# A reordered prologue: context loaded first, weight products between maxima, key and query work moved to GpSimd and ScalarE

**Profiler page.** One profiled execution on the slowest core, in us unless ns is written; L12 is line 12 of the kernel. 1 busy time (PEld: TensorE's weight loads), 2 busy tenths in 40 slices (PEclk: granted clock), 3 DMA queues, 4 the chain that ended last, 5 costly groups with the idle time before them and its releaser, 6 DMA issues.

```text
span 250.9 us, 3926 instructions; the slowest of 8 cores (246.2 to 250.9 us)
## 1 busy us (share of the span) xinstructions
PE 227.3 (91%) x1361; PEld 164.4 (66%) x1361; DVE 185.2 (74%) x455; ACT 143.7 (57%) x264; POOL 70.0 (28%) x75
## 2 busy tenths in 40 slices
PE   7398986699999999999999989989999999779994
PEld 2277655488786887768877778855458638354394
DVE  4096879488899799999998999946435763684554
ACT  2337574987798766878667968761543152252020
POOL 4141271243744232482424653700000000000200
PEclk9769999999999999999999999999999999999999
DMA  5999704000000000001900000003000000000000
GB/s 93 282 226 238 258 0 167 4 0 0 0 3 0 3 0 3 1 0 21 321 16 1 0 3 1 0 9 87 0 3 0 3 0 1 0 0 3 0 3 5
DMA packets 6819, 11.00 MB, mean 44 GB/s; under 512 B 752, under 2 KB 4496, under 8 KB 6544
## 3 DMA queue, kind: packets, MB, share of 16 engines
q1 hardware_dynamic: 6368, 10.11, 14.6%
q10 hardware_dynamic: 432, 0.64, 0.9%
HBM read 10.72 MB, written 0.03 MB: 43 GB/s over the span
## 4 chain that ended last, share of the span: by engine, by line
PE 55%; DVE 25%; ACT 8%; issue 5%; DMA 4%; POOL 2%; ACTq 0%; DVEq 0%
PE mx L462 18%; PE ps_o L462 16%; PE ps_s L462 12%; DVE probl L395 5%; PE setup L462 5%; DMA arena<-in_Wq 4%; DVE junk L1246 4%; ACT probh L995 2%; DVE Qh L418 1%; POOL probl L395 1%; ACT wvo L937 1%; DVE w2q L1176 1%; ACT prob L989 1%; DVE tern L1161 1%; DVE w2q L1184 1%
## 5 line engine op out<-in xcount | busy, mean ns | idle before, releaser
L395 POOL TENSOR_TENSOR probl<-prob,probh 128x512 fp32r<-128x512 f32 x33 | 50.0, 1514 | 72.2 <-ACT probh L995 72.0
L989 ACT ACTIVATE prob<-ps_s,maskb 128x512 f32<-128x512 f32 x68 | 46.8, 689 | 9.4 <-PE ps_s L462 6.0
L995 ACT CAST probh<-prob 128x512 fp32r<-128x512 f32 x68 | 42.2, 621 | 16.1 <-PE ps_o L462 13.9
L1246 DVE CUSTOM_DVE_ANT_0 junk<-mx,maskrow 128x512 bf16<-128x512 f32 x64 | 41.2, 687 | 3.8 <-PE mx L462 3.7
L462 PE MATMUL ps_o<-warm 128*128 128x512 bf16 x124 | 34.5, 398 | 1.5 <-POOL warm L1569 1.5
L395 DVE TENSOR_TENSOR probl<-prob,probh 128x512 fp32r<-128x512 f32 x35 | 28.8, 824 | 8.0 <-ACT probh L995 7.8
L462 PE MATMUL ps_s<-Ql,xTh 128*128 128x512 f32 x68 | 27.3, 402 | 2.7 <-ACT prob L989 1.9
L462 PE MATMUL ps_o<-probl,xh 128*128 128x512 f32 x64 | 26.5, 413 | 1.0 <-DVE probl L395 0.9
L462 PE MATMUL mx<-xTh,Qh 128*128 128x512 f32 (+1 forms) x80 | 26.1, 386 | 1.2 <-DVE Ql L1239 0.9
L462 PE MATMUL ps_s<-Qh,xTl 128*128 128x512 f32 x68 | 27.0, 397 | 0.0
L462 PE MATMUL ps_s<-Qh,xTh 128*128 128x512 f32 x68 | 26.9, 395 | 0.0
(11 more groups left out here) (299 smaller groups left out, 372.2 us busy)
## 6 DMA issues: line engine op xcount, KB each, us to landing
w2q<-in_w SPq DMA_DIRECT2D x1, 1152.0 KB, 14.1
arena<-in_Wkv SPq DMA_DIRECT2D x2, 512.0 KB, 10.9
xf<-in_ctx SPq DMA_DIRECT2D x2, 512.0 KB, 11.2
xf<-in_ctxT SPq DMA_DIRECT2D x1, 1024.0 KB, 4.9
wkT<-in_ctx SPq DMA_DIRECT2D x1, 1024.0 KB, 5.7
wsq<-in_squares SPq DMA_DIRECT2D x1, 648.0 KB, 10.1
prob<-in_swiglu_out SPq DMA_DIRECT2D x1, 576.0 KB, 4.6
arena<-in_Wq ACTq DMA_DIRECT2D x1, 512.0 KB, 9.9
```

What stands on the lines that cost most here:

```text
L395: eng.tensor_tensor(probl[:, n % 3, :], prob[:, n % 3, :], probh[:, n % 3, :].bitcast(F32), ALU.subtract).then_inc(s_pl[low_engine(n)], 1)
L989: act.activation(prob[:, n % 3, :], ps_s[n % 2][:, :], ACT.Exp, bias=maskb[:, i:i + 1]).then_inc(s_exp, 1)
L995: act.copy(probh[:, n % 3, :], prob[:, n % 3, :]).then_inc(s_ph, 1)
L1246: mx_done(dve.tensor_tensor_reduce(junk[:, MX_NUMBER[step] % MXB, :], mx[:, :], maskrow[:, 512 * c:512 * c + 512], 1.0, -3.0e38, ALU.add, ...
```

**Starting point.**

| | us |
|---|---|
| time, median of 3 (252.33 to 254.83) | 252.38 |
| the profiled execution's own time | 252.76 |
| its span on the slowest core (core 3; the others 246.2 to 249.9) | 250.9 |
| busy: TensorE / VectorE / ScalarE / GpSimd | 227.3 / 185.2 / 143.7 / 70.0 |

**Computes.**

```python
def _L0_xattn_ref(x, latents, mask, g1, b1, g2, b2, Wq, Wkv, Wout):   # x: context 2048 x 128, latents: 128 x 128
    xn = layer_norm(x, g1, b1)
    ln_lat = layer_norm(latents, g2, b2)
    q = ln_lat @ Wq                                       # 16 heads of 64
    kv = jnp.concatenate([xn, ln_lat], axis=1) @ Wkv
    ...
    weight = jnp.einsum('bhld,bhnd->bhln', q * scale, k * scale)
    weight = jnp.where(full_mask[:, None, None, :], weight, neg)
    weight = jax.nn.softmax(weight.astype(jnp.float32), axis=-1)
    out = jnp.einsum('bhln,bhnd->bhld', weight, v)
    ...
    return out @ Wout
...
x = x + _L0_xattn_ref(ctx_1024, _layernorm(x, axis=-1), mask_BxS2_bk0, ...)
```

**Patch.**

- Loads: the context goes first on one queue; on the other the first 256 columns of Wkv, the first 256 of Wq and the rest of Wq. The rest of the key half of Wkv follows the context.
- Queries: the affine of the latents' norm is applied as the turned latents are copied (`turn`), so Wq is used as loaded and the `wq` products are gone; the query chunks come as 2, 2 and 4, the last two among the maxima.
- Keys: a tile's column 0 is no longer normalised; VectorE normalises tiles 0 to 3 and 8 to 11, ScalarE 4 to 7 and 12 to 15 (with shifts made by GpSimd). GpSimd copies `xh` itself ahead of its subtraction. The maxima of pass 0 go over the first half of the context for all heads, then the second, with the third held bank and the last key turns between the halves.
- Warm-up matmuls: 10 and 2 more.
- Query rows: `qrow` is summed by GpSimd from `Qh` and `Ql`, no longer copied by ScalarE, in every pass.
- ScalarE does the next pass's query steps between the first exponentials, and the last two `wvo` copies after the third.

```diff
...
+BESIDE = {0: [("wv", 0)], 1: [("wv", 1)], 3: [("wvo", 0), ("wvo", 2)], 5: [("wvo", 4), ("wvo", 6)], 6: [("wv", 2)],
+          8: [("wv", 3)], 10: [("wvo", 1), ("wvo", 3)], 12: KEY_FILLS[KEYS_FIRST:]}
...
 def pass_steps(k):
+    maxima = [("max", k, i) for i in range(4 * QH)]
+    if k == 0:
+        maxima = [("max", 0, 4 * h + 2 * j + c) for j in range(2) for h in range(QH) for c in range(2)]
+        maxima.insert(14, ("q", 0, 2))
+        maxima.insert(11, ("q", 0, 1))
+        maxima.insert(2 * QH, ("key", 0, HELD))
+    return [("Q", k, i) for i in range(2)] + [("lat", k, 0)] + maxima + [("mT", k, 0)]
...
-LATENT_STEPS = [("mask", 0, i) for i in range(4)] + [("key", 0, CT // 4)] + [("q", 0, i) for i in range(2)]
+LATENT_STEPS = [("mask", 0, i) for i in range(4)] + [("turn", 0, 0), ("key", 0, CT // 4), ("q", 0, 0)]
...
+QUERY_CHUNKS = ((0, 2), (2, 4), (4, 8))
...
+SAVE_SLOTS = (5, 7)
...
@@ SyncE's queue
-            sp.dma_start(wkv_sb[:, 0:1024], A["Wkv"][:, 0:1024]).then_inc(d_wk, 16)
             for j in range(2):
                 ts = slice(8 * j, 8 * j + 8)
                 sp.dma_start(xf[:, ts, :], A["ctx"].rearrange("(p t) d -> p t d", t=CT)[:, ts, :]).then_inc(d_ctx[j], 16)
+            sp.dma_start(wkv_sb[:, 256:1024], A["Wkv"][:, 256:1024]).then_inc(d_wk[1], 16)
             sp.dma_start(wkv_sb[:, 1024:], A["Wkv"][:, 1024:]).then_inc(d_w0, 16)
...
@@ TensorE
+                elif name == "q":
+                    first, end = QUERY_CHUNKS[i]
+                    for c in range(first, end):
+                        last = mm(mx[:, P * (c - first):P * (c - first) + P], wq_sb[:, P * c:P * c + P], latT[:, :])
...
-            for step in LATENT_STEPS[:-2]:
+            for step in LATENT_STEPS[:4]:
                 mx_step(step)
-            for step in QUERY_FILLS:
-                setup(*step)
-            for step in LATENT_STEPS[-2:]:
+            keep_warm(10)
+            setup(*KEY_FILLS[0])
+            for step in LATENT_STEPS[4:]:
                 mx_step(step)
-            for step in KEY_FILLS:
-                setup(*step)
+            keep_warm(2)
             for step in pass_steps(0)[:2]:
                 mx_step(step)
-            for i in range(HELD):
+            for step in KEY_FILLS[1:KEYS_FIRST]:
+                setup(*step)
+            for i in range(2):
                 held_keys(i)
             for step in pass_steps(0)[2:]:
+                if step == ("key", 0, HELD):
+                    held_keys(2)
                 mx_step(step)
                 for fill in BESIDE_MAXIMA.get(step, []):
                     setup(*fill)
...
@@ ScalarE
+                if name == "turn":
+                    act.wait_ge(d_cols, 16)
+                    mx_read(act, step)
+                    mx_done(act.activation(latT[:, :], mx[:, 0:P], ACT.Identity, bias=cols[:, 3:4], scale=cols[:, 1:2]), step)
...
-                    if k:
-                        mx_wait_done(act, ("mT", k - 1, 0))
-                    act.copy(qrow[:, i:i + 3:2, :, :].rearrange("o j v q -> o v j q"),
-                             mx[0:1, :].rearrange("o (v j q) -> o v j q", v=2, j=2))
...
+            def key_part(j):
+
+                act.wait_ge(k_shift, j + 1)
+                for t in range(8 * j + 4, 8 * j + 8):
+                    ins = act.activation(xf[:, t, 1:P], xf[:, t, 1:P], ACT.Identity, bias=shift[:, t:t + 1], scale=rstd[:, t:t + 1])
+                ins.then_inc(k_xa, 1)
...
-            act.dma_start(wq_sb, A["Wq"]).then_inc(d_wq, 16)
+            act.dma_start(wkv_sb[:, 0:256], A["Wkv"][:, 0:256]).then_inc(d_wk[0], 16)
+            act.dma_start(wq_sb[:, 0:256], A["Wq"][:, 0:256]).then_inc(d_wq[0], 16)
+            act.dma_start(wq_sb[:, 256:], A["Wq"][:, 256:]).then_inc(d_wq[1], 16)
...
             for n in range(1, LEAD + 1):
                 expo(n)
                 if n < LEAD:
                     high(n)
+                    mx_step(GAP_STEPS[n - 1])
+            for step in GAP_WVO:
+                setup(*step)
...
@@ VectorE
             key_stats(0)
+            key_variance(0)
             for step in LATENT_STEPS:
                 mx_step(step)
             key_stats(1)
-            for j in range(2):
-                key_normalise(j)
+            key_normalise(0)
+            key_variance(1)
+            for step in pass_steps(0)[:2]:
+                mx_step(step)
+            key_normalise(1)
...
@@ GpSimd
+            def key_shift(j):
+
+                c = slice(8 * j + 4, 8 * j + 8)
+                pool.wait_ge(k_rstd, 3 + j)
+                link(pool.tensor_tensor(shift[:, c], mv[:, c, 0], rstd[:, c], ALU.mult))
+                pool.tensor_scalar(shift[:, c], shift[:, c], -1.0, None, ALU.mult).then_inc(k_shift, 1)
+
+            def query_row(k, i):
+
+                mx_wait_done(pool, ("Q", k, 1))
+                if k:
+                    mx_wait_done(pool, ("mT", k - 1, 0))
+                h = slice(2 * i, 2 * i + 2)
+                pool.tensor_tensor(qrow[:, h, :, :], Qh[0:1, k % 2, h, :, :].bitcast(F32), Ql[0:1, k % 2, h, :, :].bitcast(F32),
+                                   ALU.add).then_inc(k_row, 1)
+
             def key_split(j):
 
                 ts = slice(4 * j, min(4 * j + 4, KT))
-                pool.wait_ge(k_xh, (j + 1) % 5 + 1)
+                keys_ready(pool, j)
+                link(pool.tensor_copy(xh[:, ts, :], xf[:, ts, :]))
                 pool.tensor_tensor(xl[:, ts, :], xf[:, ts, :], xh[:, ts, :].bitcast(F32), ALU.subtract).then_inc(k_split, 1)
...
             for j in range(2):
                 key_power(2 + j)
-            for j in range(2):
-                pool.wait_ge(k_xf, 2 + j)
+                key_shift(j)
                 key_ones(slice(8 * j, 8 * j + 8))
-            for j in (4, 0, 1, 2, 3):
+            pool.wait_ge(k_xf, 3)
+            key_split(4)
+            for i in range(2):
+                query_row(0, i)
+            for j in range(4):
                 key_split(j)
...
+                if k + 1 < NQ and (n - 1) % KT in SAVE_SLOTS:
+                    query_row(k + 1, SAVE_SLOTS.index((n - 1) % KT))
```

More of the change, by code:

```diff
@@ L64 @@
 QUIET = {"rel", "scale", "divide", "round", "clip", "scaled"}
-QUERY_FILLS = [("wq", i) for i in range(2)]
 KEY_FILLS = [("wk", i) for i in range(4)]
-VALUE_FILLS = [("wv", i) for i in range(4)]
-EARLY = len(QUERY_FILLS + KEY_FILLS)
+KEYS_FIRST = 3
 TURNS = ([("ff", 0)] + [("bias", i) for i in range(3)] + [("w1T", 0), ("bias", 3), ("w2T", 0)]
          + [(w, i) for i in range(1, 5) for w in ("w1T", "w2T")])
-SETUP_FILLS = QUERY_FILLS + KEY_FILLS + VALUE_FILLS + [("wvo", i) for i in WVO_ORDER[:MAX_FILLS + GAP_FILLS]] + [s for s in SETUP_STEPS if s[0] not in QUIET] + TURNS
+BESIDE = {0: [("wv", 0)], 1: [("wv", 1)], 3: [("wvo", 0), ("wvo", 2)], 5: [("wvo", 4), ("wvo", 6)], 6: [("wv", 2)],
+          8: [("wv", 3)], 10: [("wvo", 1), ("wvo", 3)], 12: KEY_FILLS[KEYS_FIRST:]}
+SETUP_FILLS = KEY_FILLS[:KEYS_FIRST] + sum(BESIDE.values(), []) + [("wvo", i) for i in WVO_ORDER[MAX_FILLS:MAX_FILLS + GAP_FILLS]] + [s for s in SETUP_STEPS if s[0] not in QUIET] + TURNS
 assert len(SETUP_SLOTS) <= TILES
@@ L85, in pass_steps @@
 def pass_steps(k):
-    keys = [("key", 0, HELD)] if k == 0 else []
-    return ([("Q", k, i) for i in range(2)] + keys + [("lat", k, 0)] + [("max", k, i) for i in range(4 * QH)]
-            + [("mT", k, 0)])
+    maxima = [("max", k, i) for i in range(4 * QH)]
[5 more added lines that the diff above has]
+    return [("Q", k, i) for i in range(2)] + [("lat", k, 0)] + maxima + [("mT", k, 0)]
 GAP = 2
-LATENT_STEPS = [("mask", 0, i) for i in range(4)] + [("key", 0, CT // 4)] + [("q", 0, i) for i in range(2)]
+LATENT_STEPS = [("mask", 0, i) for i in range(4)] + [("turn", 0, 0), ("key", 0, CT // 4), ("q", 0, 0)]
 def mx_slots(k):
@@ L116, in halves @@
     return steps[:middle], steps[middle:]
-BESIDE_MAXIMA = {("max", 0, i): steps for i, steps in
-                 zip((0, 2, 5, 7, 9, 11, 14), [[step] for step in VALUE_FILLS] + [[("wvo", i) for i in WVO_ORDER[j:j + 2]] for j in range(0, MAX_FILLS, 2)])}
+FIRST_MAXIMA = [step for step in pass_steps(0) if step[0] == "max"]
+BESIDE_MAXIMA = {FIRST_MAXIMA[j]: steps for j, steps in BESIDE.items()}
 GAP_STEPS = pass_steps(1)[:GAP]
[L124 to L129, removed]
+GAP_WVO = [("wvo", i) for i in WVO_ORDER[MAX_FILLS:MAX_FILLS + GAP_FILLS]]
 MX_ORDER = LATENT_STEPS + pass_steps(0) + GAP_STEPS
@@ L203, in build @@
         early = sb("early", [P, FE * P])
-        wq2 = early[:, 0:H * DH]
         qT = early[:, H * DH:H * DH + 8 * P].rearrange("p (c q) -> p c q", c=8)
@@ L234, in build @@
         rstd = sb("rstd", [P, KT])
+        shift = sb("shift", [P, CT])
         xs = sb("xs", [P, P])
@@ L287, in build @@
         d_con = sem("constants_loaded")
-        d_wk, d_wq = sem("key_weights_loaded"), sem("query_weights_loaded")
+        d_wk = [sem("first_key_weights_loaded"), sem("key_weights_loaded")]
```

(129 more changed lines are left out.)

**Estimate beforehand.** The path before the TensorE-full loop was taken as VectorE's: maxima 9.9 us earlier, less 2 for the longer stretch, plus 1.5 at the first exponential, less 1.5 for clock and bubbles: about 7.9 net, 244.5 us, range 240 to 249.

**Effect.** Faster: a run takes 0.86% less time than it did.

The changed kernel takes 251.25 us (median of 20 runs, 250.37 to 254.21) beside 253.4 us for the kernel before on the same chips (20 runs). The ratio is 0.9914 (95% interval 0.9893 to 0.9935): 0.9% faster, clear of noise, and a quarter of the 7.9 us that were forecast. The profiled execution took 251.47 us, its slowest core, core 2, 249.6.

What follows compares the result with a forecast made beforehand.

Steps and rivals of the forecast that it cites:

- the 7.9 us that were forecast: Whole kernel: net saving of about 7.9 us from the stretch before the main loop, giving 244.5 us.
- a saving ahead of the loop reaches the end: Main loop: TensorE is full there, 49.13 of 50 us, so time saved ahead of it should reach the end.
- The maxima from 17.7 us on, 9.9 earlier: Before the loop: with the context loaded first, VectorE's path starts the full maxima from about 17.7 us, 9.9 us earlier.
- the sum: Path to first maximum: loads at 93, then 282 GB/s, context halves near 8.5 and 11.3 us, then VectorE's steps.
- The longer stretch: Among the maxima: two query steps, one key fill and the last key turns moved in make it 2 us longer.
- The first exponential, 1.5 us gained: After the first scores: the first exponential, which began 2.5 us after them, gains 1.5 us.
- The 1.5 us set aside for clock and bubbles: Across the saving: another 1.5 us taken off for a lower clock in new pauses and for bubbles.
- The way to a slower time: GpSimd's ten serial microseconds finish after first scores, delay early tiles, row sums crowd its loop work: 255 us; slower 0.03.

**Why the prediction was wrong.**

The main cause of the small gain: the change starts the maxima of the first pass 5.7 us earlier (median of the cores; 6.5 between the slowest), and gives 4.7 of them back between the first maximum and the first scores, a stretch that grew from 16.0 to 20.8 us. VectorE's sixteen reductions cost the same 0.69 us each; it waits 5.7 us for TensorE there instead of 2.3. TensorE's program puts value and output weight products ahead of the maxima, and these wait for copies by ScalarE, which now also normalises keys. From ScalarE's copy of the first turned keys to the first scores it took 22.2 us on all eight cores, also on the three where VectorE's first maximum came 1.0 us later in it: TensorE and ScalarE set this pace, not VectorE. With the value and output weight products left out of both kernels the stretch is 16.0 us in the changed kernel and 13.35 in the one before, and the changed kernel leads by 4.7 us instead of 2.2. So the products account for 2.1 of the 4.7 us, and the steps that the change moved in (last query chunks, a key product, the key turns between the halves) for 2.6. On the one core whose clock stayed up without the products (0.998) the stretch was 15.0 us, which makes it 3.1 and 1.6. How much of the products' extra is ScalarE's key work, 1.52 us in the chain of waits at the head of the stretch, stays open: no run took it out.

Step by step:

- That a saving ahead of the loop reaches the end: right. With the key half of Wkv put back ahead of the context the first maximum came 2.7 us later and the time rose by 1.1%, some 2.8 us. The loop's passes two to four kept their length (92.1 us against 91.9).
- The maxima from 17.7 us on, 9.9 earlier, on a path that is VectorE's: mis-sized, and on the slowest core the path was another. They began at 21.1 us there, 6.5 earlier. The context's halves were first used at 9.5 and 13.15 us, not 8.5 and 11.3: the second slice moved 179 GB/s on this core, where the sum took the 282 of before. From the second half on VectorE's own steps took 6.45 us, and the sum had 6.4. But then VectorE waited 0.93 us for TensorE, whose first queries had waited for the first part of Wq until 13.36 us and whose folded queries and two key products came behind that; and it took 0.61 us for the latents' maximum. Neither was in the sum.
- The longer stretch, given as 2 us for the steps moved in: this is the step that failed most. It measured 4.7. For the moved steps alone 2 us was near, as they cost 1.6 to 2.6 with the weight products left out. What the prediction put at nothing, without a reason, is that the same products would cost 2.1 to 3.1 us more in the new order. It set the new work beside the 11.50 us that TensorE was busy in a 14 us window, which reads as if the idle rest could take some of it in. But between the maxima TensorE was busy 10.86 of 13.18 us before and 15.00 of 18.36 after, 82% both times: the work there grew by 4.1 us and the idle time, with its hand-overs to ScalarE and VectorE, grew by 1.0 instead of shrinking.
- The first exponential, 1.5 us gained: the wrong sign. It came 1.5 us sooner after the first scores (0.97 us instead of 2.51), but the time from the first scores to the end of the first pass went from 33.06 to 33.34 us. With ScalarE's old order put back into the changed kernel that pass took 32.2 us, and from the first scores to the end of the span the cores took 1.1 us less, though the kernel's median time, 251.01 us, did not move clear of noise. Query copies between the first exponentials hold up the second and third, and TensorE waits for those.
- The 1.5 us set aside for clock and bubbles: a dip came, but the kernel before had more of it. On the slowest core the granted clock was 0.77 between 13.4 and 20.9 us, and the folded queries took TensorE 2.08 us there where the kernel before, at full clock, took 1.16; VectorE waited 0.93 us at the end of it. From 10 to 20 us it had 0.83, the slowest core of the kernel before 0.66; and only three of the eight cores dipped in that stretch, where six did before.
- The way to a slower time, GpSimd's key splits and row sums holding up the loop: it did not happen. The splits were done by 30.6 us, ahead of the first scores at 41.9, and GpSimd's low parts in the loop kept their 1.52 us.

In the sum, on the slowest cores: 6.5 earlier, 4.7 back in the stretch, 0.3 in the first pass, 0.2 in the others, 1.3 us left of the span; over the timed runs 2.2. Against the forecast the start fell 3.4 us short, the stretch 2.7 and the first exponential 1.8; the 1.5 us set aside make up for a part.

The banks may be part of it. The products between the maxima take two banks in turn in both kernels; the changed one puts the key products on the same two, where the kernel before spread them over five. TensorE waited 0.47 us for ScalarE's copies of key products ahead of the first value product, a wait that the kernel before does not show. Ahead of the first two pairs of output weight products it waited 0.38 and 0.56 us for other copies, hardly more than the 0.30 and 0.56 of before, so by these waits the banks are a small part. The Trainium skill, "Perfetto Trace Analysis", section Matmuls, says that independent groups should rotate through different banks so that one's evacuation overlaps the next one's matmuls; the first of these waits agrees with it; more banks were not tried.

**What to carry to other kernels.**

When work is moved into a stretch, ask which engine's program sets the stretch's length before adding the work up: here VectorE, whose reductions the stretch is there for, was waiting, and TensorE ahead of it, with its hand-overs to ScalarE, set the pace. An earlier start is worth only what the stretches behind it don't take back, so measure from milestone to milestone and not at the start alone. Change one thing at a time: the load order by itself was worth 2.8 us, more than the whole bundle of 2.2, and one part of the bundle (ScalarE's new order) made the first pass 1.2 us longer in the traces.

**What the runs showed of the hardware.**

- The loads' speed at the start varies by core for the same program. From 6 to 12 us of the changed kernel four cores moved 167 to 182 GB/s and four 320 to 353, in one execution, with the DMA engines 85 to 102% busy; in the kernel before the eight moved 230 to 316. The rate alone did not decide how early a core was: core 0, at 175 GB/s, had its first scores at 39.36 us, core 1, at 320, at 40.87. The first scores spread over 3.6 us among the cores (38.26 to 41.90), and the core that had them last was the slowest. What makes a core's loads slow was not tried out.
- With the context on one queue and the first weights on the other, the 128 KB of Wq's first part, behind 128 KB of Wkv on its queue, landed 11.2 us after their issue on the slowest core. The Trainium skill, "DMA: Bandwidth & Descriptors", section Issuing engines are not separate DMA queues, says that transfers started from several engines run on the same 16 DMA engines, and that issuing from several saves only the issue time; the landing agrees.
- With the weight products left out of the kernel before, TensorE had 15 matmuls from 27.5 to 37.5 us and its granted clock there was 0.62; from 37.5 to 46 us it was 0.50, the lower of its two levels (1.2 GHz). With the products in, the kernel before kept 1.00 from 27 to 50 us. Here it cost little, as VectorE set the pace there: from the first scores to the end of the span the cores took 206.4 to 207.9 us, and 207.0 to 207.3 with the products in. A run that leaves work out still needs its clock read beside its time.
